# Attention scores from split parts by DMA lay-out, against plain fp32 with two heads on two halves of the partitions

## The edit

Queries and keys stay as the projections give them, in one plain fp32 tile (a_qk): the pair's first head on partitions 0 to 63, the second on 64 to 127. The high and low parts, VectorE's subtraction and the lay-out DMAs go. A score is one plain fp32 matmul on 64 partitions for each head and chunk of keys, and the two heads follow each other chunk by chunk. A step is now a query block with both heads (8 steps a pair in place of 16 units), the narrowest chunk is 128 columns in place of 256, the values come between the transposes of the two heads, and the first two units of the second head have their transposes copied by VectorE, too.

```diff
--- before.py
+++ after.py
@@ -103,7 +103,7 @@
...
-        w = min(512, max(256, width - at))
+        w = min(512, width - at)
...
-BY_DVE = [u % 2 == 1 and u >= 4 for u, r in ROUND_OF]
+BY_DVE = [u % 2 == 1 for u, r in ROUND_OF]
 DVE_BEFORE = [sum(BY_DVE[:at]) for at in range(NR + 1)]
 ACT_BEFORE = [at - DVE_BEFORE[at] for at in range(NR + 1)]
-LAG = 2
 VALUES_LAG = 2
-PROJECT_AT = (0, 2, 5, 7)
-SCALES_AT = 11
+PROJECT_AT = (1, 2, 3, 4)
+SCALES_AT = 6
...
-        q_s = [sb(f"a_q{k}", [P, 2, T], F32R, ctx=mem) for k in range(2)]
-        k_a = [sb(f"a_ka{k}", [P, 2, T], F32R, ctx=mem) for k in range(2)]
-        k_b = [sb(f"a_kb{k}", [P, 2, T], F32R, ctx=mem) for k in range(2)]
-        high = sb("a_high", [P, 2, T], F32R, ctx=mem)
-        low = sb("a_low", [P, 2, T], F32R, ctx=mem)
+        qk = [sb(f"a_qk{k}", [P, 2, T], ctx=mem) for k in range(2)]
...
-                def lay_out(n, k, c):
-
-                    lo, hi = slice(0, D), slice(D, P)
-                    col = slice(c * 512, (c + 1) * 512)
-                    def move(dst, src):
-                        sp.dma_start(dst.bitcast(F32), src.bitcast(F32)).then_inc(qk_ready[k][c], DMA)
-                    sp.wait_ge(low_done, 4 * n + 2 * c + 1)
-                    move(q_s[k][lo, 0, col], high[lo, 0, col])
-                    move(q_s[k][hi, 0, col], low[lo, 0, col])
...
-                    if not is_last(n):
-                        lay_out(n + 1, 1 - k, 0)
-                        lay_out(n + 1, 1 - k, 1)
...
-                    need(pe, low_done, 4 * n + r)
+                    need(pe, qk_done, 4 * n + r)
...
-                def score(n, k, u):
-                    i, h = u // 2, u % 2
-                    if u == 0 or u == QT:
-                        pe.wait_ge(qk_ready[k][u // QT], QK * (half(n, k) + 1))
-                    need(pe, max_done, UNITS * n + u - 1)
+                def score(n, k, i):
+
+                    if i == 0 or i == QT // 2:
+                        pe.wait_ge(qk_done, 4 * n + (2 if i == 0 else 4))
+                    need(pe, max_done, UNITS * n + 2 * i)
                     for at, w in chunks(i):
-                        for part, keys in enumerate((k_a[k], k_b[k])):
-                            mm = pe.matmul(p_s[h][:, at:at + w], q_s[k][:, h, i * P:(i + 1) * P],
-                                           keys[:, h, at:at + w], start=(part == 0), stop=(part == 1))
+                        for h in range(2):
+                            mm = pe.matmul(p_s[h][:, at:at + w], qk[k][h * D:(h + 1) * D, 0, i * P:(i + 1) * P],
+                                           qk[k][h * D:(h + 1) * D, 1, at:at + w], start=True, stop=True)
                     mm.then_inc(s_done, 1)
...
-                    for u in range(UNITS):
-                        score(n, k, u)
-                        if u >= LAG:
-                            turn(n, u - LAG)
+                    for i in range(QT):
+                        score(n, k, i)
+                        if i in PROJECT_AT and not is_last(n):
+                            project(n + 1, 1 - k, PROJECT_AT.index(i))
+                        if i == SCALES_AT and not is_first(n):
+                            turn_scales(n - 1)
+                        if i >= 1:
+                            turn(n, 2 * i - 2)
                         elif not is_first(n):
-                            turn(n - 1, UNITS + u - LAG)
-                        if u % 2 == 1:
-                            i = (u - 1 - LAG - VALUES_LAG) // 2
-                            if i >= 0:
-                                values(n, k, i)
-                            elif not is_first(n):
-                                values(n - 1, 1 - k, QT + i)
-                        if u in PROJECT_AT and not is_last(n):
-                            project(n + 1, 1 - k, PROJECT_AT.index(u))
-                        if u == SCALES_AT and not is_first(n):
-                            turn_scales(n - 1)
+                            turn(n - 1, UNITS - 2)
+                        if i >= VALUES_LAG:
+                            values(n, k, i - VALUES_LAG)
+                        elif not is_first(n):
+                            values(n - 1, 1 - k, QT + i - VALUES_LAG)
+                        if i >= 1:
+                            turn(n, 2 * i - 1)
+                        elif not is_first(n):
+                            turn(n - 1, UNITS - 1)
...
-                def part_high(n, k, r):
+                def keep_qk(n, k, r):
                     act.wait_ge(projected, 4 * n + r + 1)
-                    if r % 2 == 0 and not is_first(n):
-                        act.wait_ge(qk_ready[1 - k][r // 2], QK * (half(n - 1, 1 - k) + 1))
-                    act.copy(high[:, r % 2, (r // 2) * 512:(r // 2 + 1) * 512], p_p[:, :]).then_inc(high_done, 1)
+                    if r == 0:
+                        need(act, s_done, QT * (n - 1))
+                    act.copy(qk[k][:, r % 2, (r // 2) * 512:(r // 2 + 1) * 512], p_p[:, :]).then_inc(qk_done, 1)
...
-                    for u in range(UNITS):
-                        if u >= LAG:
-                            take(n, u - LAG)
+                    for i in range(QT):
+                        if i in PROJECT_AT and not is_last(n):
+                            keep_qk(n + 1, 1 - k, PROJECT_AT.index(i))
+                        if i >= 1:
+                            take(n, 2 * i - 2)
                         elif not is_first(n):
-                            take(n - 1, UNITS + u - LAG)
-                        exponent(n, k, u)
-                        if u in PROJECT_AT and not is_last(n):
-                            part_high(n + 1, 1 - k, PROJECT_AT.index(u))
+                            take(n - 1, UNITS - 2)
+                        exponent(n, k, 2 * i)
+                        exponent(n, k, 2 * i + 1)
...
-                def part_low(n, r):
-                    dve.wait_ge(high_done, 4 * n + r + 1)
-                    col = slice((r // 2) * 512, (r // 2 + 1) * 512)
-                    dve.tensor_tensor(low[:, r % 2, col], p_p[:, :], high[:, r % 2, col].bitcast(F32),
-                                      ALU.subtract).then_inc(low_done, 1)
-
                 def maximum(n, k, u):
 
                     i, h = u // 2, u % 2
                     w = BLOCKS[u] * P
                     need(dve, exp_done, UNITS * n + u - 1)
-                    held(dve, s_done, UNITS * n + u + 1, spot[:, u % 4:u % 4 + 1])
+                    held(dve, s_done, QT * n + i + 1, spot[:, u % 4:u % 4 + 1])
...
-                    for u in range(UNITS):
-                        if u % 2 == 0:
-                            i = (u - 2 - LAG - VALUES_LAG) // 2
-                            if i >= 0:
-                                result(n, k, i)
-                            elif not is_first(n):
-                                result(n - 1, 1 - k, QT + i)
-                        maximum(n, k, u)
-                        if u >= LAG:
-                            take(n, u - LAG)
+                    for i in range(QT):
+                        maximum(n, k, 2 * i)
+                        maximum(n, k, 2 * i + 1)
+                        if i >= VALUES_LAG:
+                            result(n, k, i - VALUES_LAG)
                         elif not is_first(n):
-                            take(n - 1, UNITS + u - LAG)
-                        if u - 1 in PROJECT_AT and not is_last(n):
-                            part_low(n + 1, PROJECT_AT.index(u - 1))
-                        if u == 3 and not is_first(n):
+                            result(n - 1, 1 - k, QT + i - VALUES_LAG)
+                        if i >= 1:
+                            take(n, 2 * i - 1)
+                        elif not is_first(n):
+                            take(n - 1, UNITS - 1)
+                        if i == 1 and not is_first(n):
                             invert(n - 1, 1 - k)
-                        if u == SCALES_AT + 1 and not is_first(n):
+                        if i == SCALES_AT and not is_first(n):
                             keep_scales(n - 1)
```

More of the change, by code:

```diff
@@ L549, in attend @@
         v_ready = [sem(f"a_v_ready{k}") for k in range(2)]
-        qk_ready = [[sem(f"a_qk_ready{k}{c}") for c in range(2)] for k in range(2)]
         y_out = [sem(f"a_y_out{k}") for k in range(2)]
         projected = sem("a_projected")
-        high_done = sem("a_high_done")
-        low_done = sem("a_low_done")
+        qk_done = sem("a_qk_done")
         s_done = sem("a_s_done")
@@ L568, in attend @@
         scaled = sem("a_scaled")
-        QK = 12 * DMA
         NA, ND = ACT_BEFORE[NR], DVE_BEFORE[NR]
@@ L656, in _ @@
                 load_values(0, 0)
-                lay_out(0, 0, 0)
-                lay_out(0, 0, 1)
                 both(sp, body)
@@ L693, in turn_scales @@
                     if not (isinstance(n, int) and n >= NP - 2):
-                        pe.wait_ge(low_done, 4 * (n + 3))
```

(62 more changed lines are left out.)

## The program it belongs to

```python
latent_kv = x @ w_kv_down
kv = latent_kv @ w_kv_up
k, v = (kv[..., :HD], kv[..., HD:])
q = (x @ w_q).reshape(Bx, Tx, N_HEAD, HEAD_SIZE)
att = jnp.einsum('bqhd,bkhd->bhqk', q, k) * HEAD_SIZE ** (-0.5)
att = jnp.where(causal, att, -jnp.inf)
att = jax.nn.softmax(att, axis=-1)
y = jnp.einsum('bhqk,bkhd->bqhd', att, v)
return y.reshape(Bx, Tx, HD) @ w_out
```

## The kernel as it stood

| what | value |
|---|---|
| time, median of 3 runs | 2118.9 us (2117.43 to 2120.49) |
| profiled execution, its own time | 2121.44 us |
| its span in the trace | 2119.5 us |
| PE busy | 1840.6 us (87%) |
| PEld (weight loads) busy | 1499.2 us (71%) |
| DVE busy | 1106.1 us (52%) |
| ACT busy | 800.0 us (38%) |
| POOL busy | 305.1 us (14%) |

### Profiler output for the unedited kernel

The page is one execution under the profiler, slowest core; times in us unless marked ns, Lnnn a source line. Parts: engine busy times, 40 slices in busy tenths (PEclk is TensorE's granted clock), DMA queues, the critical chain, the costliest instruction groups (busy, mean ns, idle before and its releaser), DMA issues. The chain is left out here.

```text
span 2119.5 us, 46502 instructions
## 1 busy us (share of the span) xinstructions
PE 1840.6 (87%) x13484; PEld 1499.2 (71%) x13485; DVE 1106.1 (52%) x3526; ACT 800.0 (38%) x1952; POOL 305.1 (14%) x332
## 2 busy tenths in 40 slices
PE   7979999999999999999999477761999999999800
PEld 3447777777777777777778366651899999999700
DVE  5546666666666667666666155443233333333246
ACT  2346666666666666666666000000111111111100
POOL 1000101001011010110110123333000000000075
PEclk9989999999999999999999788885999999999955
DMA  4665565665655656656564566552555455455365
GB/s 164 256 171 133 139 173 137 155 155 134 167 145 143 166 135 164 148 140 166 139 150 104 166 199 218 188 166 80 190 191 176 175 190 179 174 189 179 107 218 178
DMA packets 249265, 346.85 MB, mean 164 GB/s; under 512 B 23740, under 2 KB 165796, under 8 KB 249096
## 3 DMA queue, kind: packets, MB, share of 16 engines
q1 hardware_dynamic: 229752, 296.60, 49.4%
q0 software_dynamic: 14544, 43.92, 5.6%
q10 hardware_dynamic: 4928, 5.82, 0.8%
HBM read 180.42 MB, written 65.17 MB: 116 GB/s over the span
## 5 line engine op out<-in xcount | busy, mean ns | idle before, releaser
L826 DVE CUSTOM_DVE_ANT_0 a_s<-a_ps,causal 128x640 f32<-128x640 f32 (+7 forms) x512 | 385.4, 753 | 304.4 <-issue 238.7
L780 ACT ACTIVATE a_p<-a_s,a_nmax 128x640 f32<-128x640 f32 (+7 forms) x512 | 398.8, 779 | 57.5 <-DVE a_nmax L826 50.1
L705 PE MATMUL a_ps<-a_ka,a_q 128*128 128x512 f32 (+2 forms) x768 | 352.4, 459 | 0.0
L720 PE MATMUL a_pt<-ident,a_p 128*128 128x128 f32 x2304 | 336.4, 273 | 0.1
L734 PE MATMUL a_py<-a_pT,a_v 128*64 128x128 f32 x4608 | 308.1, 278 | 0.9 <-issue 0.9
L720 PEld LDWEIGHTS a_pt<-ident,a_p 128*128 128x128 f32 x2304 | 272.0, 140 | 27.6 <-issue 0.6
L793 ACT COPY a_pT<-a_pt 128x512 f32<-128x512 f32 (+3 forms) x448 | 191.5, 457 | 257.9 <-PE a_pt L720 257.9
L734 PEld LDWEIGHTS a_py<-a_pT,a_v 128*64 128x64 f32 x4608 | 246.3, 136 | 43.8 <-issue 43.1
L1338 PEld LDWEIGHTS e_ph<-e_xT,e_w 128*128 128x128 f32 x2272 | 267.4, 194 | 7.3 <-issue 2.5
L1338 PE MATMUL e_ph<-e_xT,e_w 128*128 128x128 f32 x2272 | 268.1, 277 | 3.1 <-DMA e_w<-in_L_ffn_W_dram 2.1
L705 PE MATMUL a_ps<-a_kb,a_q 128*128 128x512 f32 (+2 forms) x768 | 261.7, 348 | 0.0
(11 more groups left out here) (161 smaller groups left out, 1469.6 us busy)
## 6 DMA issues: line engine op xcount, KB each, us to landing
e_w<-in_L_ffn_W_dram SPq DMA_DIRECT2D x71, 1024.0 KB, 4.9
values<-b_v SPq DMA_DIRECT2D x32, 512.0 KB, 2.9
a_v<-values SPq DMA_DIRECT2D x32, 512.0 KB, 4.1
a_q<-a_high SPq DMA_DIRECT2D x128, 128.0 KB, 3.1
a_q<-a_low SPq DMA_DIRECT2D x128, 128.0 KB, 3.0
a_ka<-a_high SPq DMA_DIRECT2D x128, 128.0 KB, 2.7
a_ka<-a_low SPq DMA_DIRECT2D x128, 128.0 KB, 2.6
a_kb<-a_high SPq DMA_DIRECT2D x128, 128.0 KB, 2.4
```

The lines of the kernel that those rows point to most:

```text
L705: mm = pe.matmul(p_s[h][:, at:at + w], q_s[k][:, h, i * P:(i + 1) * P], keys[:, h, at:at + w], start=(part == 0), stop=(part == 1))
L720: mm = pe.transpose(p_t[at % 2][:, (j % 4) * P:(j % 4 + 1) * P], prob[:, u % 4, j * P:(j + 1) * P], ident[:, :])
L780: act.activation(prob[:, u % 4, 0:w], scor[:, u % 2, 0:w], ACT.Exp, scale=-1.0, bias=nmax[:, k, u:u + 1], accum_out=rsum[:, k, u:u + 1]).t ...
L826: dve.tensor_tensor_reduce(out=scor[:, h, 0:w], in0=p_s[h][:, 0:w], in1=causal[:, T - w:T], scale=-SCALE, scalar=3e38, op0=ALU.add, op1=AL ...
```

## On the chip

Slower: a run takes 2.2% more time than it did.

| what | before | after |
|---|---|---|
| time, median | 2118.16 us (2116.73 to 2120.49) | 2163.86 us (2163.29 to 2168.91) |
| ratio, after to before | | 1.022, 95% interval 1.0202 to 1.0238 |
| span of the profiled execution | 2119.5 us | 2162.4 us |

The change made the kernel 45.7 us slower. The forecast had the direction, but put the loss at 96 us, about double.

What follows compares the result with a forecast made beforehand. The prediction took TensorE to bound the attention. New scores at 10.5 us plus 2.2 for shape changes, less 9.7 for old scores, gave 3.0 us a pair, 96 over 32 pairs: 2215 us, range 2125 to 2285.

Steps and rivals of the forecast that it cites:

- halves of the array that stand idle: Scores: a head's second record waits for its first, idling one half as each step begins and ends; 2.8 us a pair.
- changes of shape: Attention on TensorE: each of 8 steps enters and leaves another array shape once more, about 2.2 us a pair.
- faster streams: Scores on TensorE: plain fp32 takes 7.7 us for one head's 4,608 columns, against 9.7 a pair for the old fp32r scores.
- TensorE sets the pace: Attention: TensorE busy 128.00 of 128 us, VectorE 86, ScalarE 83; removing lay-out DMAs and the 11.0 us subtraction leaves path unchanged.
- The three parts that it named: Shape changes, read from the values: about 0.1 us lost going in, 0.17 coming out, 0.1 before the next stream.
- lead-ins: Old scores' starts: first to second 0.33 us against 0.24 later, raising a pair from 9.1 to 9.7 us.
- The sum: Scores in the attention: 10.5 + 2.2 - 9.7 = 3.0 us a pair, 96 us over 32 pairs.
- The case for the other side: Scores: halves overlap at once, shape changes hide; saves about 0.5 us a pair, 2103 us; chance of over 0.2% faster 0.18.

## Afterwards

### Why the forecast had the direction right and double the size

The main cause is TensorE's change between shapes of its array. The scores on 64 partitions stand between transposes and projections on 128, so that each of eight steps a pair goes into the 64-partition shape and back, which it did not do before. With one 128-partition fp32 matmul in place of the two half-height ones (it adds up the scores of the two heads, so this only measures time), and the same order and columns, the kernel took 2081.4 us in place of 2163.9: 82.5 us. A tiny matmul added 256 times to the kernel before cost 85.5 us more on 64 partitions than on 128, 0.33 us for each time in and out. Nothing else of the change is slower: with its order of work and the old scores the kernel took 2113.8 us, 3 under the one before, and from there plain fp32 in the common shape took off another 32 us. The steps -3, -32 and +82 lead from one kernel to the next, so that they add up to the 45.7 us measured (within the 1.6 us by which the kernel before differed between two measurements) whatever their causes are; that the last of them is the shape rests on the tiny matmul, which gave the same price by itself.

The direction was in part luck. The forecast had three terms a pair: 2.8 us for halves of the array that stand idle, 2.2 for the changes of shape, 2.0 off for faster streams. The first was wrong; without it the sum would have been +0.2 us a pair, 6 us in all, hardly a direction. In fact the kernel became slower since the changes of shape cost 2.47 and the faster streams gave only 0.83. Putting that gain 1.2 us too large hid a part of the 2.8 put too much, so that the loss was forecast at double and not at more.

- **TensorE sets the pace, and the DMAs and VectorE's subtraction that go were off the path.** Right. The DMA share of the attention fell from 0.60 to 0.18 and VectorE's load with it, and a pair got longer. One small gain was missed: with no lay-out ahead of the first score the first pair ended 6.8 us sooner (189.2 for 196.0 us; with the old scores and their lay-out put back, 196.0 again).
- **Each step pays about 0.28 us to enter and leave another shape, 2.2 us a pair.** Right, and somewhat low: 0.31 us a step and 2.47 a pair between the changed kernel and the one with a single shape, 0.33 with the tiny matmul. The three parts that it named (0.1 going in, 0.17 coming out, 0.1 before the next stream) make 0.37 a step and 3.0 a pair; the 2.2 holds only the first two. The tiny matmul had 0.09 going in, 0.10 between its own two records, 0.12 coming out and 0.02 behind. The forecast read the price from the values, which change the shape to two halves of output columns; changing to two halves of rows costs much the same. The Trainium skill says, in TensorEngine Tiling (Array Packing), section Tiling Modes, that changing the tiling mode, not just the tile, drains the engine. The traces agree in so far as the first weight load in the other shape started 0.20 us after the last transpose's start, where without a change of shape it started within 0.01 us of it.
- **At each end of a step one half of the array stands idle, since a head's second record waits for its first: 2.8 us a pair.** Wrong; this is the step that failed. Both heads' first records start together, 7 ns apart, so that 512 columns for both heads take two records' time (0.86 us at the pace of one shape), not three, and the 2.8 us a pair, 90 us in all, were nothing. Nor does it hang on the order of the program: with all of the first head's chunks issued ahead of the second's, the kernel took 2161.3 us, where one-after-the-other starts would have cost an estimated 109 us (0.85 us in four steps of each of 32 pairs). The forecast had only the length of a group of values to go by, which both readings fit to about 0.1 us. The starts of its single records would have told: in the kernel before, the first two records of the values at 545.96 start 7 ns apart (545.964 and 545.971), the next two 7 ns apart again (546.124 and 546.131).
- **Without idle halves the plain fp32 scores stream 2.0 us a pair less than the old ones (7.7 for 9.7).** Too large: 0.83 us (31.67 us a pair with the old scores and 30.84 with plain fp32, both in the new order and one shape). The old side was given its lead-ins, the new side bare columns; but there the lead-in stands ahead of the step, where six transposes take 0.71 us to the score's start and with the old scores 0.63. Eight times 0.08 us are about half of the 1.2 us missing; the wait of 0.3 us a pair for VectorE's copies, in the kernel with plain fp32 in one shape alone, is another part, and the rest is open.
- **The sum.** Forecast: -2.0 + 2.8 + 2.2 = +3.0 us a pair, 96 us. Measured: -0.83 for the streams, 0 for idle halves, +2.47 for the shapes, -0.09 for the order (31.76 to 31.67), +1.55 a pair and 47.9 us over 31 distances; the sooner start takes 6.8 back, and the stages behind the attention add 1.8.
- **The case for the other side** had the halves overlap from the first record and the shape changes hide behind the streams, for 2103 us. Its first half was true and its second was not: the changes of shape hid behind nothing and cost 82 us.

### What to carry to other kernels

Two half-height matmuls at a time make up for the doubled cost of half-used partitions, but each visit to another shape of TensorE's array cost about a third of a microsecond here, with 64 columns in it as with 1,024. Count visits before you split an array: put the matmuls of one shape together, or make each visit long. Where one engine was busy all the time, taking work from the others gave nothing; and whether two parts of the array overlap from the first record is read from the starts of single records, not from a group's length.

### What the runs showed of the hardware

- The change of shape has a price of its own, 0.33 us in and out (85.5 us over 256 visits), at a granted clock of 1.00, the 2.4 GHz level. It falls in about equal parts on the way in (0.20 us to the start in place of 0.11), between the visiting matmul's own two records (0.16 in place of 0.06) and on the way out (0.20 in place of 0.08).
- Each row half takes its own next matmul. With both chunks of the first head (512 and 128 columns) issued first, two records of 512 columns still started 14 ns apart, and all four of the two heads started ahead of the first of 128 columns. The Trainium skill says, in TensorE: Matmul & The Clock Gate, section Part 3 on row and column tiling, that tiles overlap with starts some 4 ns apart; here they were 7 ns apart, of the same order. The Trainium skill also says there that matmuls start strictly in program order, which this run does not bear out for two halves.
- A plain fp32 matmul on all partitions, 0.86 us for 512 columns in one shape, was cheaper than two fp32r matmuls for each of two heads with split parts: 30.84 us a pair against 31.67. The run with that shape adds up the two heads' scores; it shows that the type was not what made the change slower.
